# A fused attention block on eight cores: mask written into opened banks by ScalarE and VectorE, feed forward's second layer with tokens on partitions, residuals added by VectorE, one weight load split, new orders on all engines

**Trace summary.** How to read it: one execution, slowest core, us unless ns; L and a number is a source line. 1 busy time by engine, 2 the same in 40 slices (tenths; PEclk the granted TensorE clock), 3 DMA queues, 4 the chain that set the end, 5 groups by cost and what they waited for, 6 DMA issues and landing times.

```text
span 59.7 us, 1403 instructions; the slowest of 8 cores (58.8 to 59.7 us)
## 1 busy us (share of the span) xinstructions
PE 54.5 (91%) x474; PEld 40.1 (67%) x474; DVE 36.2 (61%) x96; ACT 27.5 (46%) x89; POOL 10.7 (18%) x30
## 2 busy tenths in 40 slices
PE   2999978999999999999999999999999996997770
PEld 0333328685679866789795595996988985774630
DVE  1864027629992995195673795977988232457440
ACT  0260026604999330122464999796997400006200
POOL 4913000289950000006700000000000000000000
PEclk9999999999999999999999999999999999999999
DMA  0689989999999987100000000000000000000011
GB/s 0 108 60 294 273 281 322 362 248 333 355 368 342 298 265 250 69 5 0 0 11 5 0 0 0 0 0 0 0 11 0 0 0 0 11 0 0 0 33 44
DMA packets 2562, 6.49 MB, mean 109 GB/s; under 512 B 304, under 2 KB 780, under 8 KB 2300
## 3 DMA queue, kind: packets, MB, share of 16 engines
q1 hardware_dynamic: 2224, 5.74, 32.0%
q10 hardware_dynamic: 332, 0.67, 3.8%
HBM read 6.29 MB, written 0.11 MB: 107 GB/s over the span
## 4 chain that ended last, share of the span: by engine, by line
PE 88%; DVE 3%; ACT 2%; issue 2%; ACTq 0%
PE banks L646 17%; PE banks L664 12%; PE banks L816 8%; PE banks L651 7%; PE banks L797 6%; PE banks L807 6%; PE banks L826 4%; PE banks L683 3%; PE banks L717 3%; PE banks L872 3%; PE banks L852 2%; PE banks L756 2%; PE banks L837 2%; PE banks L706 2%; PE banks L727 2%
## 5 line engine op out<-in xcount | busy, mean ns | idle before, releaser
L412 ACT ACTIVATE prob<-banks,mx_x 112x375 f32<-112x375 f32 x16 | 9.0, 579 | 0.6 <-DVE mx_x L573 0.6
L573 DVE TENSOR_REDUCE mx_x<-banks 112x1 f32<-112x375 f32 x16 | 7.7, 541 | 2.5 <-PE banks L807 2.5
L664 PE MATMUL banks<-warm 128*128 128x512 bf16 x19 | 7.3, 545 | 1.2 <-DVE warm L459 1.2
L816 PEld LDWEIGHTS banks<-identf,prob 112*128 112x128 f32 x48 | 4.8, 141 | 1.3 <-ACT prob L412 0.5
L816 PE MATMUL banks<-identf,prob 112*128 112x112 f32 x48 | 5.6, 263 | 0.0
L664 PEld LDWEIGHTS banks<-warm 128*128 128x128 bf16 x19 | 2.3, 129 | 4.5 <-issue 3.0
L298 POOL TENSOR_TENSOR rstd<-veps,half 112x1 f32<-112x1 f32 (+1 forms) x3 | 2.0, 670 | 17.8 <-DVE veps L453 17.8
L646 PE MATMUL banks<-x3T,w_sb 128*128 128x112 f32 x32 | 4.2, 274 | 0.0
L797 PEld LDWEIGHTS banks<-hT,w_sb 128*128 128x128 f32 x32 | 3.7, 192 | 0.5 <-ACT prob L412 0.5
L553 DVE COPY prob2T<-banks 128x448 f32<-128x448 f32 x6 | 3.6, 619 | 0.7 <-PE banks L816 0.7
L807 PE MATMUL banks<-k2T,qT_x 32*112 32x375 f32 x32 | 4.0, 519 | 0.0
(11 more groups left out here) (138 smaller groups left out, 99.9 us busy)
## 6 DMA issues: line engine op xcount, KB each, us to landing
w_sb<-w SPq DMA_DIRECT2D x2, 1024.0 KB, 14.4
wqk_sb<-wqk SPq DMA_DIRECT2D x1, 512.0 KB, 5.8
wkv_sb<-wkv SPq DMA_DIRECT2D x1, 512.0 KB, 11.6
wproj_sb<-wproj SPq DMA_DIRECT2D x2, 256.0 KB, 13.4
wq_sb<-wq SPq DMA_DIRECT2D x2, 256.0 KB, 14.5
y_in<-y SPq DMA_DIRECT2D x1, 384.0 KB, 8.2
yT_sb<-yT ACTq DMA_DIRECT2D x1, 384.0 KB, 9.9
wkT_sb<-wkT ACTq DMA_DIRECT2D x1, 256.0 KB, 7.8
```

Of the source, the lines that this page charges most:

```text
L412: act.activation(prob2[:, h, 0:J], tile(t)[0:T, 0:J], ACT.Exp, bias=mx["x"][:, h:h + 1], accum_out=sums["x"][:, h:h + 1]).then_inc(emptied ...
L573: dve.tensor_reduce(mx["x"][:, h:h + 1], tile(f"x_s {n} {r}")[0:T, 0:J], AX.X, ALU.max, negate=True)\
L664: mm(banks[:, b, :], warm[:, 0:P], warm[:, :], start=True, stop=True)
L816: last = tr(t[:, T * i:T * i + T], prob2[:, h, P * r:P * r + P], identf[0:T, 0:T])
```

**Old kernel.**

| what | before |
|---|---|
| time, median of 3 runs | 61.55 us (61.49 to 61.63) |
| profiled execution: time, span of the slowest core | 61.59 us, 59.7 us |
| TensorE busy | 54.5 us, 91% of the span |
| VectorE, ScalarE, GpSimd busy | 36.2, 27.5, 10.7 us |
| chain that ended last | TensorE 88%, VectorE 3%, ScalarE 2%, issue 2% |
| warm-up matmuls (128x512, bfloat16) | 19 of mean 545 ns; the first nine take 4.02 us |
| granted TensorE clock | 1.0 in the mean on every core |
| HBM read | 6.29 MB |

**Reference program.**

```python
def layer0(tgt, src):                     # 112x256, 375x256
    q, k, v = split(layernorm1(tgt) @ sa_wqkv)
    wei = q @ k.T * 256**-0.5             # per head, causal and padding mask
    result = tgt + softmax(wei) @ v @ sa_wproj + sa_bproj
    k2, v2 = split(layernorm2(src) @ ed_wkv)
    q2 = layernorm2(result) @ ed_wq
    result = result + softmax(q2 @ k2.T * 256**-0.5) @ v2 @ ed_wproj + ed_bproj
    h = relu(layernorm3(tgt) @ ff_w1 + ff_b1)        # 112x1024
    return result + h @ ff_w2 + ff_b2
def layer1(x, y, mask):                   # one head of 256 channels
    q, k, v = x @ Wq.T + bq, y @ Wk.T + bk, y @ Wv.T + bv
    return softmax(where(mask == 0, -1e9, q @ k.T)) @ v + x
```

**Patch.** The mask of the self-attention is no longer multiplied into the four score banks by TensorE. The four banks are opened by warm-up matmuls on zeros, and ScalarE (three) and VectorE (one) copy the mask over them (`sa_m`); the scores are then accumulated on top. Seven more warm-up matmuls stand in the list in place of 17 at the start and 2 at the end. The feed forward's second layer is computed with tokens on partitions, as eight steps `ffn_d` of 256 columns each in one bank; VectorE adds the residual to it (`pre2`), and two transposes (`pre_T`) bring it to channels on partitions, where two `ffn_dn` tiles of 112 columns stood before. The residual x plus bias is no longer multiplied into the projection's bank (`sa_xb`); VectorE adds it (in `ln2_stats`) and layer norm 2 reads SBUF. The load of wq and wk becomes two, all large loads go through SyncE's queue in a new order, and the lists of the three engines are written anew. The declarations of the new buffers and semaphores are left out below.

```diff
@@ -44,32 +44,35 @@
 PE_ORDER = steps("""
-    warm 6 @0, warm 3 @1, cols @2, warm 8 @3, pad @4, x_T 0 @5, x_T 1 @6, k 1 @7, q 1 @0, q 0 @1, k 0 @3,
-    sa_hide 1 @2, sa_hide 3 @5, sa_hide 2 @6, sa_hide 0 @4, sa_s, k1 1 @7, k1 0 @1, v @0, sa_t 3 @3, sa_t 1 @4,
-    sa_t 0 @5, sa_t 2 @2, y_T 0 @7, y_T 1 @6, ffn_up 0 @3, ffn_up 1 @5, ffn_up 2 @0, k2 0 @7, sa_R 0 @6, sa_pv 0 @2,
-    sa_pv 2 @4, sa_pv 3, sa_pv 1, k2 1 @5, sa_xb @3, sa_R 1 @6, v2 1 @0, sa_half, sa_proj, v2 2 @1, ffn_up 3 @2,
-    ffn_up 7 @6, v2 0 @4, ln2_T 0 @0, ln2_T 1 @7, ffn_up 5 @1, q2 0 @6, ffn_up 4 @0, ffn_up 6 @7, x_s 0 0 @4,
-    x_s 0 1 @1, x_s 1 2 @6, x_s 0 3 @5, q2 1 @2, x_s 1 1 @0, x_s 1 0 @7, x_s 1 3 @3, x_s 0 2 @2, ffn_dn 0 @1,
-    x_s 2 2 @4, x_s 2 1 @5, x_s 2 0 @2, x_s 2 3 @3, x_t 0 1 @6, x_t 0 2 @1, ffn_dn 1 @7, x_t 0 0 @6, x_s 3 1 @0,
-    x_s 3 3 @4, x_s 3 2 @1, x_s 3 0 @3, x_t 1 1 @2, x_t 1 2 @5, x_t 2 0 @6, x_t 1 0 @7, v1 0 @4, x_t 2 1 @0,
-    x_t 2 2 @7, x_t 3 0 @3, x_t 3 2 @1, x_R 1 @6, x_t 3 1 @5, x_R 0 @7, x_pv 0 0 @0, x_pv 0 1, x_pv 2 0 @6,
-    x_pv 0 2, x_pv 2 1, x_pv 1 0, x_pv 2 2, x_pv 1 1, x_pv 1 2, x_pv 3 0, x_pv 3 1, x_pv 3 2, x_half @1, x_proj,
-    q1 0 @2, q1 1 @5, l1_r2 @3, l1_s @7, v1 2 @0, v1 1 @6, l1_t 0 @1, l1_t 1 @2, l1_out 0 @5, l1_out 1 @0, warm 2 @7
+    warm 1 3 @0, warm 1 4 @1, warm 1 2 @2, sa_hide 0 @3, warm 1 1 @4, cols @5, sa_hide 3 @6, warm 1 7 @7,
+    warm 1 6 @0, sa_hide 2 @1, sa_hide 1 @2, warm 1 5 @4, x_T 0 @7, pad @0, x_T 1 @4, k 0 @5, q 0 @0, k 1 @7,
+    q 1 @4, sa_s, v @5, k1 0 @0, k1 1 @7, sa_t 3 @4, sa_t 1 @2, ffn_up 0 @6, sa_t 2 @1, sa_t 0 @3, y_T 1 @5,
+    y_T 0 @2, ffn_up 4 @4, sa_pv 0 @3, sa_pv 1, sa_pv 2 @1, sa_pv 3, ffn_up 7 @5, sa_R 0 @6, sa_R 1 @4, ffn_up 5 @7,
+    ffn_up 1 @0, sa_half @6, sa_proj, ffn_up 2 @4, k2 1 @3, k2 0 @1, ln2_T 0 @0, ln2_T 1 @2, v2 0 @7, q2 0 @6,
+    v2 1 @0, x_s 1 3 @2, x_s 1 0 @4, x_s 1 1 @1, x_s 1 2 @5, ffn_up 6 @6, q2 1 @3, v2 2 @7, x_s 0 1 @0, x_s 0 0 @6,
+    x_s 0 3 @1, x_s 3 2 @3, ffn_up 3 @4, ffn_d 0 @5, ffn_d 1, ffn_d 2, x_s 2 3 @2, x_s 2 0 @7, x_s 2 1 @4,
+    x_s 0 2 @3, ffn_d 3, ffn_d 4, ffn_d 5, x_s 3 3 @6, x_s 2 2 @1, x_s 3 1 @0, x_s 3 0 @2, x_t 1 0 @4, ffn_d 6,
+    ffn_d 7, x_t 0 0 @7, x_t 0 1 @3, x_t 2 2 @1, x_t 0 2 @4, x_t 2 1 @5, x_t 2 0 @2, x_t 1 2 @0, x_t 3 0 @6,
+    x_t 1 1 @3, x_t 3 1 @1, x_t 3 2 @0, pre_T 0 @2, x_R 1 @6, x_R 0 @7, x_pv 0 0 @4, x_pv 0 1, x_pv 0 2,
+    x_pv 2 0 @5, x_pv 1 0, x_pv 2 1, x_pv 1 1, x_pv 1 2, x_pv 2 2, x_pv 3 0, x_pv 3 1, x_pv 3 2, pre_T 1 @3,
+    x_half @7, x_proj, v1 0 @1, q1 0 @2, q1 1 @0, l1_s @6, l1_r2 @4, v1 2 @5, v1 1 @3, l1_t 0 @7, l1_t 1 @2,
+    l1_out 0 @0, l1_out 1 @1
     """)
 ACT_ORDER = steps("""
-    x_T 0, k 1, q 0, q 1, k 0, sa_exps 3, sa_exp 1, k1 1, sa_exp 0, sa_exp 2, sa_t 3, sa_t 0, v, y_T 0, sa_t 2,
-    sa_R 0, ffn_up 2, sa_R 1, v2 1, v2 2, ln2_T 0, v2 0, ffn_up 5, q2 0, ffn_up 4, ffn_up 6, res, q2 1, x_exp 0 1,
-    x_exp 0 0, x_exp 0 3, x_exp 0 2, x_exp 1 3, x_exp 1 2, ffn_dn 0, x_exp 1 0, x_t 0 1, x_exp 1 1, x_exp 2 2,
-    x_exp 2 3, x_exp 2 0, x_exp 2 1, ffn_dn 1, x_exp 3 3, x_exp 3 1, x_exp 3 0, x_exp 3 2, x_t 1 2, x_t 2 2,
-    x_t 3 2, x_t 1 1, x_t 3 0, x_R 0, l1_exp, v1 0, l1_t 0
+    x_T 0, sa_m 2, sa_m 0, sa_m 3, q 0, k 1, q 1, sa_exps 3, sa_exp 1, sa_exp 2, sa_exp 0, sa_t 1, sa_t 3, sa_t 0,
+    sa_t 2, y_T 1, ffn_up 0, k1 1, sa_R 0, sa_R 1, ffn_up 1, ffn_up 5, k2 0, ffn_up 7, k2 1, v2 0, x_exp 1 1, q2 1,
+    x_exp 1 0, x_exp 1 2, x_exp 1 3, v2 2, x_exp 3 2, x_exp 0 0, x_exp 0 3, x_exp 0 1, x_exp 2 3, x_exp 2 1,
+    x_exp 2 0, x_exp 0 2, x_exp 2 2, x_t 1 0, x_exp 3 0, x_exp 3 1, x_exp 3 3, x_t 1 2, x_t 2 0, x_t 0 0, x_t 1 1,
+    x_t 3 1, pre_T 0, q1 1, v1 0, l1_exp, v1 2, l1_t 0, l1_t 1
     """)
 DVE_ORDER = steps("""
-    identb, x_stats, padb, cols, x_hat, x_T 1, pad, y_stats, sa_max 0, sa_max 3, sa_max 1, sa_sub 0, sa_sub 1,
-    sa_max 2, sa_sub 2, sa_sum 1, sa_sum 0, y_T 1, sa_rec 0, sa_t 1, ffn_up 1, sa_sum 2, ffn_up 0, k1 0, sa_rec 1,
-    sa_mul 0, sa_mul 1, k2 0, ln2_stats, ln2_hat, ffn_up 7, ln2_T 1, k2 1, ffn_up 3, x_max 0 1, x_max 0 0,
-    x_max 0 3, x_max 0 2, x_max 1 3, x_max 1 2, x_max 1 1, x_max 1 0, x_max 2 2, x_max 2 0, x_max 2 1, x_max 2 3,
-    x_t 0 2, x_rec 0, x_t 0 0, x_max 3 3, x_max 3 1, x_max 3 0, x_max 3 2, x_t 1 0, x_t 2 0, x_rec 1, x_t 2 1,
-    x_R 1, x_t 3 1, x_mul 0, x_mul 1, r2, q1 0, q1 1, l1_max, v1 2, l1_rec, v1 1, l1_t 1, l1_r2, l1_out 0, l1_out 1
+    x_stats, identb, padb, cols, x_hat, pad, x_T 1, sa_m 1, k 0, y_stats, sa_max 1, sa_max 3, sa_sub 1, sa_max 2,
+    sa_max 0, sa_sub 2, sa_sub 0, v, sa_sum 1, sa_sum 0, sa_rec 0, sa_sum 2, ffn_up 4, sa_rec 1, k1 0, sa_mul 0,
+    sa_mul 1, y_T 0, ln2_stats, ln2_hat, ln2_T 0, ln2_T 1, ffn_up 2, q2 0, v2 1, x_max 1 1, ffn_up 6, x_max 1 0,
+    x_max 1 2, x_max 1 3, x_max 3 2, ffn_up 3, x_max 0 0, x_max 0 3, x_max 0 1, x_max 2 3, x_max 2 1, x_max 0 2,
+    x_max 2 0, x_max 2 2, x_max 3 0, x_max 3 3, x_max 3 1, pre2, x_rec 0, x_t 0 1, x_t 2 2, x_rec 1, x_t 3 0,
+    x_t 0 2, x_t 2 1, x_R 0, x_t 3 2, x_R 1, x_mul 0, x_mul 1, pre_T 1, r2, q1 0, l1_max, l1_rec, v1 1, l1_r2,
+    l1_out 0, l1_out 1
     """)
...
@@ -266,19 +274,22 @@
                 load(name, dst[:, :, :].rearrange("p c n -> p (c n)"), src)
             load("x", x_in[:, :], x)
-            load_weight("wqk", wqk, wqk_d)
+            load_weight("wk", wk, wk_d)
+            load_weight("wq", wq, wq_d)
             load_weight("y", y_in, y)
             load_weight("wv", wv, wv_d)
+            load_weight("yT", yT, yT_d)
+            load_weight("wkT", wkT, wkT_d)
+            load_weight("w1", w1, w1_d)
+            load_weight("wq2", wq2, wq2_d)
+            load_weight("wproj", wproj, wproj_d)
             load_weight("wkv2", wkv2, wkv2_d)
             load("rows", brow[:, :, :].rearrange("p n c -> p (n c)"), rows.to_broadcast([T, 2 * C]))
-            load_weight("wproj", wproj, wproj_d)
-            load_weight("w1", w1, w1_d)
-            load_weight("wq2", wq2, wq2_d)
             load_weight("w2", w2, w2_d)
+            load("mask", mk_in[:, :], mask)
+            load_weight("wvT", wvT, wvT_d)
             load_weight("wproj2", wproj2, wproj2_d)
-            load_weight("wvT", wvT, wvT_d)
             load_weight("wq1", wq1, wq1_d)
-            load("mask", mk_in[:, :], mask)
             for o in range(CC):
                 sp.wait_ge(result_set, o + 1)
                 sp.dma_start(out[:, P * o:P * o + P], result[:, P * o:P * o + P]).then_inc(stored, 16)
@@ -330,8 +341,6 @@
         def _(act):
             act.dma_start(cols_in[:, :], cols).then_inc(loaded["cols"], 16)
             act.dma_start(padu[:, :], pad).then_inc(loaded["pad"], 16)
-            act.dma_start(wkT[:, :, :].rearrange("p c n -> p (c n)"), wkT_d).then_inc(loaded["wkT"], 16)
-            act.dma_start(yT[:, :, :].rearrange("p c n -> p (c n)"), yT_d).then_inc(loaded["yT"], 16)
             act.wait_ge(warm_set, 1)
             act.activation(starter[:, :], warm[0:1, 0:1], ACT.Exp)
@@ -402,9 +411,6 @@
                        .then_inc(emptied[BANK[s]], 1)
                 if kind in ("sa_R", "x_R"):
                     act.copy(recT["sa" if kind == "sa_R" else "x"][:, n, :], tile(s)[:, 0:T]).then_inc(emptied[BANK[s]], 1)
-                if kind == "res":
-                    act.wait_ge(rhat_set, 1)
-                    act.copy(res[:, :], tile("sa_xb")[0:T, 0:C]).then_inc(emptied[BANK["sa_xb"]], 1)
                 if kind == "x_exp":
                     h = 8 * (n // 2) + 2 * r + n % 2
                     t = f"x_s {n} {r}"
@@ -416,7 +422,13 @@
                        .then_inc(emptied[BANK[s]], 1)
                 if kind == "ffn_up":
                     act.activation(hT[:, n, :], tile(s)[:, 0:T], ACT.Relu, bias=ffb1[:, n:n + 1]).then_inc(emptied[BANK[s]], 1)
-                if kind == "ffn_dn":
+                if kind == "sa_m":
+                    t = of_bank(f"sa_hide {n}")
+                    act.wait_ge(blank[n], 1)
+                    after(act, "pad")
+                    act.copy(t[0:T, 0:NR * T].rearrange("p (q t) -> p q t", q=NR),
+                             hide[:, :].unsqueeze(1).to_broadcast([T, NR, T])).then_inc(hidden[n], 1)
+                if kind == "pre_T":
                     act.wait_ge(bsum_set, 1)
                     act.activation(pre2T[:, n, :], tile(s)[:, 0:T], ACT.Identity, bias=bsum[:, n:n + 1])\
                        .then_inc(emptied[BANK[s]], 1)
@@ -481,6 +493,16 @@
                     dve.memset(onesb[:, :], 1.0).then_inc(padb_set, 1)
                     dve.wait_ge(loaded["pad"], 16)
                     dve.tensor_scalar(padb[:, :], padu[:, :], MASKED, None, ALU.mult).then_inc(padb_set, 1)
+                if kind == "sa_m":
+                    t = of_bank(f"sa_hide {n}")
+                    dve.wait_ge(blank[n], 1)
+                    after(dve, "pad")
+                    dve.tensor_copy(t[0:T, 0:NR * T].rearrange("p (q t) -> p q t", q=NR),
```

(91 more changed lines are left out.)

**Effect.** Faster: a run takes 6.7% less time than it did.

The kernel after takes 57.42 us (median, 56.97 to 57.58) where before takes 61.52 us (61.09 to 61.63): ratio 0.9334, 95% interval 0.9264 to 0.9404, 4.1 us faster. The time lies 0.4 us under the low end of the range.

The account below looks back on a forecast made before the run. The prediction took TensorE to bound the kernel, with 88% of the chain of waits. Gains of 4.3 us less deductions of 0.8, 0.6 and 0.2 us left 2.7 us, giving 58.85 us, range 57.8 to 60.2 us.

Parts of the forecast that it names:

- what leaves its list: TensorE's whole list: work removed or moved into waits shortens the time, 4.3 us in sum before deductions.
- The feed forward: Second layer of the feed forward: from two times 1.97 us to eight 256-column matmuls, 3.52 us together, 0.4 us less.
- Moving a projection of y into the wait for the sum r2T, and r2T's transposes away: Cross-attention: v1 0 fills the r2T wait, some 0.5 us; r2T's transposes move behind layer 1's scores, 0.2 us.
- the three deductions: Losses set against the 4.3 us: clock 0.8 us, mask copies and y's statistics 0.6 us, VectorE in cross-attention 0.2 us.
- a late rise of TensorE's clock: Start, q and k: with fewer warm-up matmuls and small gaps the clock may rise later, costing 0.8 us.
- the mask's copies and y's statistics: Self-attention: scores may wait for ScalarE's mask copies, and y's statistics precede VectorE's first maximum; together 0.6 us lost.
- VectorE in the cross-attention: Cross-attention: VectorE, with three more operations, may hold TensorE up, costing 0.2 us.
- the warm-up matmuls, put at 2.0 us by themselves: Start: 11 instead of 17 warm-up matmuls end near 6.1 us, so x's transposes begin earlier, worth about 2.0 us.
- The mask was put at 0.76 us: Self-attention scores: the four mask matmuls leave TensorE's list, saving 0.76 us.

**Why the prediction was right in direction and too small.**

**Main cause.** TensorE's list became about 4 us shorter, and the new load order and lists let it run that list with few waits on loads. On the slowest core TensorE's busy time fell by 3.8 us, from 54.5 to 50.7 us, while the time fell by 4.1 us. Both parts count in the kernel after. With the mask, the residual and the feed forward given back to TensorE, the median core took 56.1 us against 55.0 us. With the old load order put back, it took 58.3 us, and the kernel 62.14 to 63.13 us, each time with late cores. In the kernel before, neither part gave anything alone: with the new load order it took 61.55 us beside 61.48 us, with six warm-up matmuls taken out 61.96 us beside 61.72 us. Both together, in the old lists, left the median core at 59.0 us against 59.4 us, and the kernel no faster (61.67 to 63.17 us). So a large part of the 4.1 us needs the new lists as well; that is a remainder, since no run put the lists back alone.

**Right: TensorE bounds, and what leaves its list was put at 4.3 us together.** The measured gain is 4.1 us, though the terms are not worth each what was written. The feed forward was put at 0.4 us, as two times 1.97 us against 3.52 us, and gave 0.2 us: its second tile took 1.79 us, two matmuls for the residual added 0.22 us each, and after has 3.65 us of matmuls and 0.34 us for two transposes, 3.99 against 4.20 us. Moving a projection of y into the wait for the sum r2T, and r2T's transposes away, was put at 0.7 us: the stretch from the cross-attention's values to the last product takes 11.40 us after and 11.31 us before, with 0.88 us of projection and 0.24 us of a transpose more in it, which makes 1.0 us.

**Wrong: the three deductions, 1.6 us together, which is the step that failed.** They were for a late rise of TensorE's clock, for the mask's copies and y's statistics, and for VectorE in the cross-attention. The late clock was put at 0.8 us. In the profiled execution of after every core took 2.0 to 2.1 us for q and k, as before, so it cost nothing. With fewer warm-up matmuls still it is a real cost: with only the four matmuls that open the mask's banks, q and k took 3.6 to 3.8 us on every core, and the kernel 58.24 us. The copies of the mask and the statistics of y were put at 0.6 us. The scores started at 9.27 us on the slowest core, right behind q and k and 2.68 us earlier than before, and no wait for VectorE or ScalarE stands at them. VectorE in the cross-attention was put at 0.2 us, and no such wait appears. What was found instead of 1.6 us, on the slowest core, are waits of 0.2 us each for wkT, for w1 and for layer norm 2. On other cores the wait for wkT reached 1.6 us; a wait for a projection's load was not among the deductions.

**Wrong in its reason: the warm-up matmuls, put at 2.0 us by themselves.** The transposes of x do start 1.94 us earlier on the slowest core, 1.5 us on the median one. But the prediction did not ask what stood behind them: on the slowest core before, yT landed at 12.0 us, 0.9 us ahead of its first matmul, and w1 at 18.5 us, 0.5 us ahead. Six warm-up matmuls less, alone, turned into waits of 1.27 us for yT and 1.08 us for w1. Put back in the kernel after, the six cost 0.4 to 0.5 us: the transposes started 1.1 us later, and half of that was taken up ahead of the projections of y, where after waits for wkT. What the early start gave was room: v is computed ahead of the projections of y, in time that would else be spent waiting for wkT. The mask was put at 0.76 us: given back to TensorE alone, the kernel took 57.25 to 57.81 us, no difference that can be measured. These two terms are 2.76 of the 4.3 us, so that the sum came within 0.2 us of the gain is partly luck.

**What stays open.** Put back one by one, the parts do not add up to 4.1 us: work given back 1.1 us, warm-up matmuls 0.5 us, load order 3.3 us on the median core, with overlaps between them. Read from the two traces of the slowest cores they do: a start 1.94 us earlier, 1.40 us out of the list (0.76 + 0.43 + 0.21), 1.0 us behind the cross-attention's values and 0.3 us less wait for x's transposes, less 0.6 us of new waits, make 4.0 us, which is what the span lost. That the new lists carry their part by placing v ahead of k1 and feed-forward work ahead of y's transposes is read from the traces and not shown by a run.

The Trainium skill, "TensorE: Matmul & The Clock Gate", section "What's actually happening", says that the throttled state is the default and that activity releases it, on a window that does not start with the kernel. The traces fit: with only four warm-up matmuls q and k took 3.6 to 3.8 us on all eight cores, and with eleven in the kernel before and the new loads, core 3 took 2.01 us for q and k and core 5 3.73 us in the same execution.

**What to carry to other kernels.**

When filling work at the start is removed, look up when each later load lands and when its first reader comes; an engine that is busy for 90% of the span may be hiding a load that ends little before its reader. Shortening the list, ordering the loads by first use and rewriting the order of work belong in one change: here fewer warm-up matmuls alone, the load order alone, and both in the old lists made no kernel faster. Judge a shorter warm-up over all cores and several executions, since the slowest core sets the time.

**What the runs showed of the hardware.**

With the old loads in the kernel after, a wait of 2.28 us on core 4 was followed by a granted clock of 0.50 for 6.35 us (18.45 to 24.80 us), and a wait of 2.33 us on core 7 likewise by 0.50 (13 to 16 us). On core 1 of the same execution a longer wait was not: the clock stayed at 1.00, and the eight transposes behind it took 0.93 us in this view, against 1.70 us on core 4:

```profile
18.56 0.67 PE L673 MATMUL banks<-x3T,w_sb 128*128 128x112 f32 x4 [2.66 <-issue]
19.06 0.93 PE L742 MATMUL banks<-identf,prob 112*112 112x112 f32 x8
```

So the length of the wait alone does not tell whether the clock falls. Waits of 1.27 and 1.08 us in the kernel before with fewer warm-up matmuls left the work behind them at its usual length (2.76 us against 2.79 us for k1). Nor is a granted clock of 1.00 enough to tell the level at the start: on core 5 of the kernel before with eleven warm-up matmuls and the new loads the row of the stretch reads 1.00 while q and k take 3.73 us (columns: stretch, its length, busy time and instructions of PE, PEld, DVE, ACT and POOL, granted clock, DMA share, GB/s):

```profile
7.70:11.50 3.80, 3.75 (x17) 3.77 (x18) 1.93 (x9) 1.26 (x5) 1.53 (x3) 1.00 1.02 293
```

There the length of equal matmuls tells it, 3.73 against 2.01 us on core 3. Moving the issue of yT from ScalarE's queue to SyncE's, behind five other loads, did not make it late: it landed at 10.6 us against 12.0 us before. The Trainium skill, "DMA: Bandwidth & Descriptors", section "Issuing engines are not separate DMA queues", says that transfers of all issuing engines share the same 16 DMA engines; with the old order in the kernel after, wq was waited for 1.1 us on the slowest core while yT and wkT were under way from ScalarE's queue, and with the new order it was not.
